# Projections of an attention stage split by token halves over two steps of TensorE, and half of the value products one step later

## The chip, the cores and the metric

The kernel runs on one core of one Trainium2 chip. The metric is the device time of one execution in microseconds. Runs of the same kernel are spread by some tenths of a per cent.

## The reference, cut to what matters

One transformer layer with 16 sequences of 256 tokens and 128 channels. The normalised rows go through attention with compressed queries and keys and, beside it, through a mixture of eight experts of which each token takes two; both are added to the input.

```python
xn = layernorm(x)                                   # 16 x 256 x 128
kv_c = rms(xn @ W_kv) * g_kv                        # rank 32
q_c  = xn @ W_q                                     # rank 64
k = concat(heads(kv_c @ W_kdec, 8), rope(heads(xn  @ W_krope, 32)))
q = concat(heads(q_c  @ W_qdec, 8), rope(heads(q_c @ W_qrope, 32)))
v = heads(kv_c @ W_vdec, 8)                         # 16 heads
out = x + softmax(causal(q @ k.T / sqrt(40))) @ v @ W_o + experts(xn)
```

What the change touches is the making of `q` and `k` (the projections with the rotation behind them) and the product of probabilities and values.

## The kernel before, in words

The program is written by hand for five engines. Each engine has its own list of instructions, in order, and waits on semaphores for the others. There are two large stages: attention, up to about 480 us of the span, and the experts after it. The change lies in attention alone.

Attention runs in beats `t` = 0 to 71 of four steps `s` each (`beats()`, line 552). All engines walk through the same beats and steps, and in each step every engine puts out what is due. Work is cut into 64 groups of four heads of one sequence, four groups a sequence. Group `g` starts with its projection in beat `g` and goes through a pipeline of later beats. In even groups the projection makes the queries of eight heads, in odd groups the keys and the values. One group does this:

- `project(g)` on TensorE, at the end of step 0 of beat `g` (lines 1641 and 1904). It has two halves of 128 tokens, `j` = 0 and 1, in two PSUM banks (`prs[:, 0]`, `prs[:, 1]`). An even group has two matmuls for each half, an odd group five. The last one raises `s_pfill`. Ahead of it stand waits: for the rotation of the group before (`s_turned`), for the values read (`s_v`), and in some beats for the router or for small products that used the same banks.
- `rotate(g)` on VectorE, first in step 1 (line 1229): one product of 128 x 640 with the cosines, for both halves. Then comes the row maximum of step 1, and behind it `rotate_turned(g)` (line 1235), two products with the sines; the last raises `s_turned`.
- GpSimd adds the two parts (line 789, step 2), ScalarE rounds (line 1009, next beat), GpSimd takes the low part (line 794), and TensorE turns the heads in four lots, one in each step from step 3 of the next beat on (`turn_parted`, line 1683; each four transposes, line 1691). ScalarE copies each lot out of PSUM (line 982).
- Scores are made twice, one head a step. First `scores_for_max` (line 1695), whose row maximum VectorE takes (`head_max`, line 1244, the reduction of line 1248); then `head_scores` (line 1721), whose exponential ScalarE takes (line 976).
- `group_values(g)` on TensorE (line 1734): eight matmuls of a group's probabilities and values. For an even group it stands in step 0 of beat `g` + 7, an odd beat; for an odd group in step 2 of beat `g` + 6, the same beat (`values_at`, line 119).

The scores for the maximum, the lots of turned heads, the turned maxima, and two units of the output projection share a ring of three PSUM banks, in the order in which TensorE makes them (`units_at`, line 130; `B_BANKS`, line 149). Unit `k` waits until unit `k` - 3 has been read (`bank_free`, line 1636). In a step the scores for the maximum come first and the turned heads second. So the turned heads of step 1 go into the bank of the scores of step 0.

In one step TensorE does, in this order: the scores for the exponential, the scores for the maximum, four transposes, and then what is due only in some steps: values, the turning of a pair of groups' output (step 0 of even beats), the projection, the turned maxima (step 2), small products of later sequences (step 2 of even beats), the output projection (step 3 of beats 4n+2). The small products (`small_rows`, line 1784, matmul of line 1792), the turned stacks (line 1796) and the router's count (line 1818) use the same two PSUM banks as the projection and wait for `s_turned` of the beat they are in.

VectorE has other work in between: the norm of the next rows, the small products' second half and the router's parts, all in step 3, and in step 0 the division of a pair's output (lines 1274 and 1278) and the adding of the output projection to the rows (line 1553).

Of the kernel before, what the change touches and what calls it, by code (L numbers as in the profile page):

```python
# [11 lines left out]
ALU = mybir.AluOpType  # L12
# [3 lines left out]
P = 128  # L16
B, T, C = 16, 256, 128
NT = T // P
TILES = B * NT
H, DC, DR = 16, 8, 32  # L20
D = DC + DR
# [19 lines left out]
PER = H // HG  # L41
NG = B * PER
STEPS = 4
PH = 2 * HG
ROW = PH * D
# [3 lines left out]
HL_SLOTS, X_SLOTS, P_SLOTS = 3, 3, 2 * HG  # L49
# [8 lines left out]
def group(g):  # L58

    return 0 <= g < NG  # L60
# [58 lines left out]
def values_at(t, s):  # L119

    if (t, s) == (LAST - 3, 1):
        return NG - 2
    if s == 0 and group(t - 7) and (t - 7) % 2 == 0 and t - 7 < NG - 2:
        return t - 7
    if s == 2 and group(t - 6) and (t - 6) % 2 == 1:
        return t - 6
    return None
# [94 lines left out]
def at_least(eng, sem, value):  # L222

    if value <= 0:
        return
    eng.wait_ge(sem, value)
# [17 lines left out]
def build(nc, x, W_kv, g_kv, W_kdec, W_vdec, W_q, W_qdec, W_krope, W_qrope, W_o,  # L244
# [8 lines left out]
    with ExitStack() as ctx:  # L253
# [3 lines left out]
        def sem(name):  # L257
            return ctx.enter_context(nc.semaphore(name))
# [11 lines left out]
        wkr = sb("wkr", [P, 2, H, DR], F32R)  # L270
        wqa = sb("wqa", [2 * RQ, H, D], F32R)
        wqb = sb("wqb", [2 * RQ, H, D], F32R)
        wkv = sb("wkv", [3 * RKV, 2, H, DC], F32R)
# [11 lines left out]
        r = [sb(f"rot_{n}", [P, NT, ROW], F32) for n in range(2)]  # L285
# [9 lines left out]
        xhl = [w[:, 2 * T * n:2 * T * (n + 1)].rearrange("p (a t) -> p a t", a=2)  # L295
               for w, n in ((wb1[1], 0), (wb1[1], 1), (wb2[1], 0))]
# [6 lines left out]
        qsT = sb("qsT", [2 * RQ, NT, P], F32R)  # L303
        ksT = [sb(f"ksT_{n}", [3 * RKV, NT, P], F32R) for n in range(2)]
# [50 lines left out]
        cos_t = table[:, 0:NT * ROW].rearrange("p (j c) -> p j c", c=ROW)  # L355
# [19 lines left out]
        prs = PR[:, :].rearrange("p (j c) -> p j c", j=NT)  # L375
# [63 lines left out]
        s_rfill = sem("first_rows_turned")  # L439
        s_sfill = sem("first_small_done")  # L440
        s_kfill = sem("first_stacks_turned")
        s_pfill = sem("projections_done")
        s_turned = sem("projections_rotated")
        s_v = sem("values_ready")
# [2 lines left out]
        s_lo = sem("heads_low_ready")  # L447
# [673 lines left out]
        def _(dve):  # L1121
            V = nc.vector
# [103 lines left out]
                steps.need()  # L1226
                V.tensor_scalar(rs[:, :], ss[:, :], 1.0 / RKV, RMS_EPS, ALU.mult, ALU.add).then_inc(s_ms, 1)

            def rotate(g):

                dve.wait_ge(s_pfill, g + 1)
                at_least(dve, s_lo, g - 1)
                V.tensor_tensor(r[g % 2][:, :, :], prs[:, :, 0:ROW], cos_t, ALU.mult)  # L1233

            def rotate_turned(g):

                rope_part = prs[:, :, 0:ROW].rearrange("p j (h d) -> p j h d", d=D)[:, :, :, DC:D]
                turned = t2[g % 2][:, :, :].rearrange("p (j h) d -> p j h d", j=NT)
                hh = DR // 2
                V.tensor_tensor(turned[:, :, :, 0:hh], rope_part[:, :, :, hh:DR], sin_t[:, :, :, 0:hh], ALU.mult)  # L1240
                V.tensor_tensor(turned[:, :, :, hh:DR], rope_part[:, :, :, 0:hh], sin_t[:, :, :, hh:DR], ALU.mult)\  # L1241
                    .then_inc(s_turned, 1)
# [265 lines left out]
            dve.wait_ge(s_rope, 16)  # L1508
            for t, s in beats():
                if s == 1 and group(t):  # L1510
                    rotate(t)
                g = begun(t, s, NEG_AT + 1)
                if g is not None:
                    low_max(g)
                g, n = staged(t, s, MAX_AT)
                if g is not None:
                    head_max(g, n)
                    if n == HG - 1:
                        negative_max(g)
                if s == 1 and group(t):  # L1520
                    rotate_turned(t)
                if (t, s) == (0, 3):
                    small_products(1, small[1])
                if (t, s) == (1, 3):
                    normalise(2)
                if (t, s) == (2, 3):
                    preset_values(V_SLOTS - 1, V_SLOTS)
                if (t, s) == (3, 3):
                    rows_low(2)
                if (t, s) == (4, 3):  # L1530
                    list_constants()
                b = batch_at(t, -4)
                if s == 3 and b is not None:
                    small_products(b, small[b])
                    assert small[b].n == SMALL_STEPS, small[b].n
                b = rows_at(t)
                if s == 3 and b is not None:
                    rows_low(b)
                if s == 3 and pair_at(t) == NG // 2 - 1:
                    dve.wait_ge(s_pv, NG)  # L1540
                    dve.wait_ge(s_bk, NG // 2 - 1)
                    V.tensor_copy(heads_out[:, :], PV_PS[:, 0:T]).then_inc(s_ev, 1)
                if s == 0 and pair_at(t - 1) is not None:
                    norm_pair(pair_at(t - 1))
                b = batch_at(t, -9)
                if s == 3 and b is not None:
                    normalise(b)
                if s == 0 and added_batch(t) in range(B - 1):
                    b = added_batch(t)
                    k = UNIT_NO[b, ("w",)]  # L1550
                    dve.wait_ge(s_bfill, k + 1)
                    at = slice(b * NT, (b + 1) * NT)
                    V.tensor_tensor(xres[:, at, :], B_PS[bank_of(k)][:, 0:T].rearrange("p (j c) -> p j c", j=NT),
                                    xres[:, at, :], ALU.add).then_inc(s_bfree[bank_of(k)], 1)
                for q, part in router_parts_at(t, s):
                    router(q, part)
                if (t, s) in LIST_AT:
                    next(listing, None)
# [73 lines left out]
        def _(pe):  # L1632
# [5 lines left out]
                if k >= B_BANKS:  # L1638
                    pe.wait_ge(s_bfree[bank_of(k)], freed(k - B_BANKS))

            def project(g):

                b, first = g // PER, 8 * (g % PER // 2)
                heads = slice(first, first + PH)
                at_least(pe, s_turned, g)
                at_least(pe, s_v, g // 2 * 2)
                if g == 0:
                    pe.wait_ge(s_wsplit, 5)
                    pe.wait_ge(s_smT, 1)
                    pe.wait_ge(s_xl, 1)  # L1650
                    pe.wait_ge(c_a, 2)
                if g == 1:
                    pe.wait_ge(s_wsplit, 6)
                    pe.wait_ge(s_smT, 2)
                if g == PER:
                    pe.wait_ge(s_smT, 4)
                    pe.wait_ge(s_xl, 2)
                b_x, b_s, b_k = rows_at(g - 1), batch_at(g - 1, -4), batch_at(g - 1, -2)
                if b_x is not None:
                    pe.wait_ge(s_xl, b_x + 1)  # L1660
                if b_s is not None:
                    pe.wait_ge(c_a, b_s * SMALL_STEPS + 2)
                if b_k is not None:
                    pe.wait_ge(s_smT, 2 * (b_k + 1))
                if group_at(g - 1, POS_AT) is not None:
                    pe.wait_ge(s_posr, group_at(g - 1, POS_AT) + 1)
                for j in range(NT):
                    ps = prs[:, j, 0:ROW]
                    if g % 2 == 0:
                        mm(ps, qsT[:, j, :], wqa[:, heads, :], start=True, stop=False, skip_group_check=True)  # L1670
                        ins = mm(ps, qsT[:, j, :], wqb[:, heads, :], start=False, stop=True, skip_group_check=True)
                        continue
                    ps = ps.rearrange("p (h d) -> p h d", d=D)
                    xh, xl = (xhl[b % X_SLOTS][:, a, j * P:(j + 1) * P] for a in range(2))
                    mm(ps[:, :, DC:D], xh, wkr[:, 0, heads, :], start=True, stop=False, skip_group_check=True)  # L1675
                    mm(ps[:, :, DC:D], xh, wkr[:, 1, heads, :], start=False, stop=False, skip_group_check=True)
                    mm(ps[:, :, DC:D], xl, wkr[:, 0, heads, :], start=False, stop=True, skip_group_check=True)
                    mm(ps[:, :, 0:DC], ksT[b % 2][:, j, :], wkv[:, 0, heads, :], start=True, stop=True, skip_group_check=True)
                    ins = mm(prs[:, j, ROW:ROW + PH * DC], ksT[b % 2][:, j, :], wkv[:, 1, heads, :],  # L1679
                             start=True, stop=True, skip_group_check=True)  # L1680
                ins.then_inc(s_pfill, 1)

            def turn_parted(g, i):

# [186 lines left out]
            for t, s in beats():  # L1871
# [29 lines left out]
                    group_values(values_at(t, s))  # L1901
                if s == 0 and pair_at(t - 1) is not None:
                    turn_pair(pair_at(t - 1))
                if s == 0 and group(t):
                    project(t)
                g = begun(t, s, NEG_AT)
                if g is not None:
                    turn_maxima(g)
# [106 lines left out]
```

## Time and profile before

| | |
|---|---|
| median of 3 runs | 688.34 us (686.59 to 688.40) |
| profiled execution | 686.96 us, span 685.2 us, granted clock 0.990 |
| PE (TensorE) busy | 640.0 us, 93% |
| DVE (VectorE) busy | 527.4 us, 77% |
| ACT (ScalarE) busy | 527.2 us, 77% |
| POOL (GpSimd) busy | 425.4 us, 62% |

Shares of busy time are means over the whole span. The stage of attention has its own; a stretch of it is shown below. PEld is TensorE's loading of weights, which runs beside its matmuls. Ends of matmuls are modelled, so the start of the weight loads is the surer mark for when TensorE goes on to the next thing. In the waits, "issue" is time in which the engine waited for nothing that the profile shows. A step of TensorE begins with the weight load of line 1728.

### The profile page before, as it was taken

The page shows a single profiled execution, that of the slowest core. Times are in us where ns is not written, and L with a number is a line of the kernel's source. Part 1 is how long each engine was busy: PE and PEld are TensorE (multiplying, and loading weights), DVE is VectorE, ACT ScalarE, POOL GpSimd, SP SyncE. Part 2 cuts the span into 40 slices and gives each one's busy share as a digit, 9 for nine tenths or more (in the row PEclk, how much of TensorE's full clock was granted, in tenths as well). Part 3 has the DMA queues.
Part 4 walks back from the last instruction along what each step waited for, and adds up shares of the span by engine and source line. Part 5 has one row for each costly group of instructions (what it writes and reads, how often), then busy time and mean ns, then how long its engine had stood idle before and what let it go on. Part 6 is the DMA issues. An engine that isn't in the chain of part 4 may idle for free.

```text
span 685.2 us, 16441 instructions
## 1 busy us (share of the span) xinstructions
PE 640.0 (93%) x5478; PEld 550.1 (80%) x5478; DVE 527.4 (77%) x1338; ACT 527.2 (77%) x1070; POOL 425.4 (62%) x435
## 2 busy tenths in 40 slices
PE   4789999899999999999999999987999999999994
PEld 3778888788888888888888888875788888888883
DVE  7677787777778876768777788765879977788895
ACT  3678888888888888888788888873877777777772
POOL 4878776797887888878787675850000001755783
PEclk9999999999999999999999999998999999999998
DMA  6303213032132130202120100334458777888653
GB/s 174 114 3 109 72 41 111 27 100 87 38 122 67 58 117 10 93 30 64 61 68 14 35 13 19 95 123 152 156 193 247 238 245 240 299 274 275 212 148 88
DMA packets 51969, 79.37 MB, mean 116 GB/s; under 512 B 6305, under 2 KB 31886, under 8 KB 51886
## 3 DMA queue, kind: packets, MB, share of 16 engines
q1 hardware_dynamic: 47358, 69.82, 31.8%
q0 software_dynamic: 4096, 8.40, 4.4%
q8 instruction: 45, 0.74, 0.5%
q14 instruction: 38, 0.31, 0.1%
q10 hardware_dynamic: 432, 0.10, 0.1%
HBM read 47.82 MB, written 29.88 MB: 113 GB/s over the span
## 4 chain that ended last, share of the span: by engine, by line
PE 62%; DVE 12%; POOL 11%; ACT 6%; issue 6%; DMA 1%; POOLq 0%; DVEq 0%; ACTq 0%; SPq 0%
PE bank L1691 7%; PE bank L1952 7%; PE projections L1861 5%; PE bank L1861 5%; PE bank L1742 4%; PE bank L1728 4%; PE bank L1956 3%; POOL QK L903 3%; PE bank L1731 3%; PE bank L1706 3%; PE bank L1709 3%; PE projections L1675 2%; DVE mx L1248 2%; POOL heads_parted L794 2%; ACT QK L982 2%
## 5 line engine op out<-in xcount | busy, mean ns | idle before, releaser
L982 ACT ACTIVATE QK<-bank 120x512 fp32r<-120x512 f32 x256 | 155.0, 607 | 21.3 <-PE bank L1691 15.8
L976 ACT ACTIVATE prob<-bank 128x384 f32<-128x384 f32 x256 | 128.0, 501 | 52.9 <-PE bank L1731 52.9
L903 POOL DMA_INDIRECT QK<-expert_outs,out_at x64 | 67.4, 1053 | 149.4 <-DMA expert_outs<-prob 130.8
L1248 DVE TENSOR_REDUCE mx<-bank 128x3 f32<-128x384 f32 x256 | 140.9, 551 | 21.0 <-PE bank L1709 19.7
L1691 PE MATMUL bank<-identr,heads_parted 128*120 128x128 f32 x1024 | 135.6, 257 | 9.1 <-POOL heads_parted L794 5.4
L794 POOL TENSOR_TENSOR heads_parted<-rot,heads_parted 128x640 fp32r<-128x640 f32 x64 | 99.9, 1561 | 35.3 <-ACT heads_parted L1009 34.9
L1691 PEld LDWEIGHTS bank<-identr,heads_parted 128*120 128x120 f32 x1024 | 104.6, 139 | 15.8 <-POOL heads_parted L794 6.3
L1586 DVE TENSOR_TENSOR QK<-vaug,QK 128x512 fp32r<-128x512 f32 x124 | 86.1, 697 | 28.8 <-ACT QK L1100 25.7
L789 POOL TENSOR_TENSOR rot<-rot,t 128x512 f32<-128x512 f32 x64 | 82.2, 1284 | 24.2 <-DVE t L1241 24.0
L1706 PE MATMUL bank<-QK 120*128 120x256 f32 x256 | 93.1, 364 | 3.2 <-DVE mx L1248 2.3
L1728 PE MATMUL bank<-QK 122*128 122x256 f32 x256 | 89.5, 350 | 3.2 <-DMA QK<-mT 3.0
L1009 ACT ACTIVATE heads_parted<-rot 128x1280 fp32r<-128x1280 f32 x64 | 82.3, 1286 | 2.1 <-POOL rot L789 2.0
L851 POOL DMA_INDIRECT expert_rows<-xn,place_of x64 | 65.0, 1016 | 21.4 <-issue 10.9
L1233 DVE TENSOR_TENSOR rot<-projections,rope_table 128x640 f32<-128x640 f32 x64 | 52.5, 821 | 32.6 <-PE projections L1679 30.7
L1731 PE MATMUL bank<-identb,mask_qk 128*128 128x256 bf16 x256 | 73.3, 286 | 0.0
L1709 PE MATMUL bank<-mask_qk,identb 128*128 128x256 bf16 x256 | 73.0, 285 | 0.0
L1729 PE MATMUL bank<-QK 122*128 122x128 f32 x256 | 57.1, 223 | 0.0
L1707 PE MATMUL bank<-QK 120*128 120x128 f32 x256 | 57.0, 223 | 0.0
L1706 PEld LDWEIGHTS bank<-QK 120*128 120x128 f32 x256 | 51.5, 201 | 5.1 <-ACT QK L982 3.4
L1728 PEld LDWEIGHTS bank<-QK 122*128 122x128 f32 x256 | 48.8, 191 | 5.2 <-DMA QK<-mT 3.1
L1266 DVE TENSOR_TENSOR mT<-bank,mT 4x256 fp32r<-4x256 f32 x64 | 26.4, 412 | 30.2 <-ACT mT L990 29.8
L1707 PEld LDWEIGHTS bank<-QK 120*128 120x128 f32 x256 | 49.4, 193 | 0.0
(253 smaller groups left out, 1579.9 us busy)
## 6 DMA issues: line engine op xcount, KB each, us to landing
wb<-weight_parts SPq DMA_DIRECT2D x46, 512.0 KB, 4.8
weight_parts<-wb SPq DMA_DIRECT2D x18, 512.0 KB, 3.3
rot<-expert_rows SPq DMA_DIRECT2D x23, 256.0 KB, 4.3
expert_outs<-prob SPq DMA_DIRECT2D x23, 256.0 KB, 4.9
xn<-in_L_ffn_W SPq DMA_DIRECT2D x16, 256.0 KB, 3.8
xn_parts<-wb SPq DMA_DIRECT2D x16, 256.0 KB, 2.8
heads_parted<-xn_parts SPq DMA_DIRECT2D x8, 512.0 KB, 5.0
expert_rows<-zeros SPq DMA_DIRECT2D x15, 256.0 KB
```

The source lines that it names most:

```text
L794: nc.gpsimd.tensor_tensor(low_of(g), rotated(g), high_of(g)[:, :, 0:D], ALU.subtract).then_inc(s_lo, 1)
L903: nc.gpsimd.indirect_dma_start(out=gy[:, t, k, :], out_offset=None, in_=outs_d[0:READY[q] * SLOTS, :], in_offset=bass.IndirectOffsetOnAxis ...
L976: act_f(prob[:, g % 2 * HG + n, :], ST_PS[n % 2][:, 0:3 * P], ACT.Exp, scale=SCALE).then_inc(s_exp, 1)
L982: act_f(stacked(g, i), B_PS[bank_of(k)][0:KQ, :].rearrange("p (h t) -> p h t", h=HG), ACT.Copy)\
L1248: V.tensor_reduce(mx[:, g % 2, 0:3, n], B_PS[bank_of(k)][:, 0:3 * P].rearrange("p (a c) -> p a c", a=3), AX.X, ALU.max, negate=True).then_ ...
L1586: V.tensor_tensor(aparts[:, m % 2, 1, c, :], act[c], high, ALU.subtract).then_inc(s_alo, 1)
L1691: ins = nc.tensor.transpose(B_PS[bank_of(k)][0:KQ, n * P:(n + 1) * P].bitcast(F32R), parted(g)[:, j * PH + 2 * n + odd, :], identr[:, :])
L1706: mm(ps[:, 0:T], q[:, P:T], kk, start=True, stop=False, skip_group_check=True)
L1707: mm(ps[:, T:3 * P], q[:, 0:P], kk[:, 0:P], start=False, stop=False, skip_group_check=True)
L1709: mm(diag, identb[:, :], mask_qk[:, :].unsqueeze(1).to_broadcast([P, 2, P]), start=False, stop=True, skip_group_check=True).then_inc(s_bfi ...
L1728: mm(ps[:, P:3 * P], k[:, 0:P], q, start=True, stop=False, skip_group_check=True)
L1731: mm(diag, mask_qk[:, :], identb[:, :].unsqueeze(1).to_broadcast([P, 2, P]), start=False, stop=True, skip_group_check=True).then_inc(s_st, 1)
```

## The change

Both halves of a projection become instructions of their own. The first half stands at the end of step 0 as before, with all the waits; the second half stands at the end of step 1, with no wait. Each raises a semaphore (`s_phalf`, `s_pfill`). On VectorE the product with the cosines is split in the same way: the first half first in step 1, the second behind the row maximum of step 1 and ahead of the products with the sines. The values of even groups move from step 0 to step 1 of the same beat, ahead of the second half of the projection. The number of matmuls and what each computes stay; VectorE has one instruction more for each group.

```diff
 def values_at(t, s):
-    if s == 0 and group(t - 7) and (t - 7) % 2 == 0 and t - 7 < NG - 2:
+    if s == 1 and group(t - 7) and (t - 7) % 2 == 0 and t - 7 < NG - 2:
         return t - 7
...
-            def rotate(g):
-
-                dve.wait_ge(s_pfill, g + 1)
-                at_least(dve, s_lo, g - 1)
-                V.tensor_tensor(r[g % 2][:, :, :], prs[:, :, 0:ROW], cos_t, ALU.mult)
+            def rotate(g, j):
+
+                dve.wait_ge((s_phalf, s_pfill)[j], g + 1)
+                if j == 0:
+                    at_least(dve, s_lo, g - 1)
+                V.tensor_tensor(r[g % 2][:, j, :], prs[:, j, 0:ROW], cos_t[:, j, :], ALU.mult)
...
                 if s == 1 and group(t):
-                    rotate(t)
+                    rotate(t, 0)
...
                 if s == 1 and group(t):
+                    rotate(t, 1)
                     rotate_turned(t)
...
-            def project(g):
-
-                b, first = g // PER, 8 * (g % PER // 2)
-                heads = slice(first, first + PH)
+            def may_project(g):
+
                 at_least(pe, s_turned, g)
                 at_least(pe, s_v, g // 2 * 2)
...
-                for j in range(NT):
...
-                ins.then_inc(s_pfill, 1)
+
+            def project(g, j):
+
+                b, first = g // PER, 8 * (g % PER // 2)
+                heads = slice(first, first + PH)
+                if j == 0:
+                    may_project(g)
+                ps = prs[:, j, 0:ROW]
+                if g % 2 == 0:
+                    mm(ps, qsT[:, j, :], wqa[:, heads, :], start=True, stop=False, skip_group_check=True)
+                    mm(ps, qsT[:, j, :], wqb[:, heads, :], start=False, stop=True, skip_group_check=True)\
+                        .then_inc((s_phalf, s_pfill)[j], 1)
+                    return
...
+                mm(prs[:, j, ROW:ROW + PH * DC], ksT[b % 2][:, j, :], wkv[:, 1, heads, :],
+                   start=True, stop=True, skip_group_check=True).then_inc((s_phalf, s_pfill)[j], 1)
...
-                if s == 0 and group(t):
-                    project(t)
+                if s < NT and group(t):
+                    project(t, s)
```

## Rows read from the trace of the kernel before

**Rows 1.** Windows, 50 to 440 us: length, busy us (instructions), clock, DMA
```profile
50.00:440.00 390.00, 374.51 (x3945) 331.35 (x3937) 299.80 (x847) 327.92 (x716) 309.26 (x303) 1.00 0.19 62
```

**Rows 2.** Waits, 50 to 440 us: who waited for whom; us, times, longest
```profile
ACT prob L976 <- PE bank L1731: 41.2, 56, 1.3
...
PEld projections L1792 <- issue: 7.7, 13, 0.6
...
PEld bank L1691 <- ACT QK L982: 4.0, 12, 0.4
...
PE bank L1762 <- ACT QK L982: 3.3, 12, 0.6
```

**Rows 3.** Timeline of beat 25, weight loads: start, length in us, instruction, idle before
```profile
174.63 0.19 PEld L1728 LDWEIGHTS bank<-QK 122*128 122x128 f32 x1
...
175.71 0.16 PEld L1742 LDWEIGHTS bank<-prob,vaug 128*32 128x32 f32 x8
...
176.50 0.19 PEld L1675 LDWEIGHTS projections<-wkr,wb 128*128 128x128 f32 x1 [0.20 <-issue]
...
177.65 0.19 PEld L1728 LDWEIGHTS bank<-QK 122*128 122x128 f32 x1
...
177.95 0.20 PEld L1706 LDWEIGHTS bank<-QK 120*128 120x128 f32 x1
...
178.26 0.42 PEld L1691 LDWEIGHTS bank<-identr,heads_parted 128*120 128x120 f32 x4
178.62 0.19 PEld L1728 LDWEIGHTS bank<-QK 122*128 122x128 f32 x1
```

**Rows 4.** Timeline of beat 25, VectorE
```profile
176.69 0.55 DVE L1248 TENSOR_REDUCE mx<-bank 128x3 f32<-128x384 f32 x1
177.88 0.82 DVE L1233 TENSOR_TENSOR rot<-projections,rope_table 128x640 f32<-128x640 f32 x1 [0.64 <-PE projections L1679]
```

**Rows 5.** Timeline of beat 28, VectorE and weight loads
```profile
197.70 0.56 DVE L1248 TENSOR_REDUCE mx<-bank 128x3 f32<-128x384 f32 x1
...
198.31 0.38 PEld L1691 LDWEIGHTS bank<-identr,heads_parted 128*120 128x120 f32 x4 [0.16 <-DVE mx L1248]
```

**Rows 6.** Timeline of beats 29, 33 and 37: first loads of steps, first maximum
```profile
202.58 0.19 PEld L1728 LDWEIGHTS bank<-QK 122*128 122x128 f32 x1
...
204.91 0.56 DVE L1248 TENSOR_REDUCE mx<-bank 128x3 f32<-128x384 f32 x1
...
230.60 0.19 PEld L1728 LDWEIGHTS bank<-QK 122*128 122x128 f32 x1
...
233.40 0.55 DVE L1248 TENSOR_REDUCE mx<-bank 128x3 f32<-128x384 f32 x1
...
234.87 0.19 PEld L1728 LDWEIGHTS bank<-QK 122*128 122x128 f32 x1
...
258.15 0.19 PEld L1728 LDWEIGHTS bank<-QK 122*128 122x128 f32 x1
...
259.77 0.55 DVE L1248 TENSOR_REDUCE mx<-bank 128x3 f32<-128x384 f32 x1
```

**Rows 7.** Timeline of beat 31: steps 0 and 2, the rows' addition
```profile
216.72 0.19 PEld L1728 LDWEIGHTS bank<-QK 122*128 122x128 f32 x1
...
218.82 0.42 DVE L1553 TENSOR_TENSOR xres<-bank,xres 128x256 f32<-128x256 f32 x1
...
221.07 0.19 PEld L1728 LDWEIGHTS bank<-QK 122*128 122x128 f32 x1
```

**Rows 8.** Timeline of beat 20, VectorE, and the load that waits for it
```profile
143.58 0.81 DVE L1233 TENSOR_TENSOR rot<-projections,rope_table 128x640 f32<-128x640 f32 x1
144.31 0.55 DVE L1248 TENSOR_REDUCE mx<-bank 128x3 f32<-128x384 f32 x1
...
145.50 0.41 DVE L1241 TENSOR_TENSOR t<-projections,rope_table 128x256 f32<-128x256 f32 x1
...
146.03 0.54 PEld L1792 LDWEIGHTS projections<-wsm,wb 128*128 128x128 f32 x4 [0.59 <-issue]
```

More of the change, by code:

```diff
@@ L441, in build @@
         s_kfill = sem("first_stacks_turned")
+        s_phalf = sem("first_half_projected")
         s_pfill = sem("projections_done")
@@ L1666, in project @@
                     pe.wait_ge(s_posr, group_at(g - 1, POS_AT) + 1)
-                for j in range(NT):
[L1668 to L1680, printed above, removed]
@@ L1681, in project @@
-                ins.then_inc(s_pfill, 1)
+            def project(g, j):
[9 more added lines that the diff above has]
+                    return
+                ps = ps.rearrange("p (h d) -> p h d", d=D)
+                xh, xl = (xhl[b % X_SLOTS][:, a, j * P:(j + 1) * P] for a in range(2))
+                mm(ps[:, :, DC:D], xh, wkr[:, 0, heads, :], start=True, stop=False, skip_group_check=True)
+                mm(ps[:, :, DC:D], xh, wkr[:, 1, heads, :], start=False, stop=False, skip_group_check=True)
+                mm(ps[:, :, DC:D], xl, wkr[:, 0, heads, :], start=False, stop=True, skip_group_check=True)
+                mm(ps[:, :, 0:DC], ksT[b % 2][:, j, :], wkv[:, 0, heads, :], start=True, stop=True, skip_group_check=True)
+                mm(prs[:, j, ROW:ROW + PH * DC], ksT[b % 2][:, j, :], wkv[:, 1, heads, :],
+                   start=True, stop=True, skip_group_check=True).then_inc((s_phalf, s_pfill)[j], 1)
```

## The prediction

> **What bounds the kernel now.** I read the windows view first, then the waits, then single beats in the timeline. In the steady stretch from 50 to 440 us, TensorE is busy 374.5 of 390 us, every other engine under 85% [rows 1]. So this stage goes at TensorE's pace, and the change moves only this stage: 64 projections and 31 of the value products. It adds no matmul and takes none away. What counts is therefore whether TensorE's waits grow or shrink, and there are only some 15 us of them to win. The reader should see two kinds. Twice in four beats TensorE waits for VectorE's rotation, for instance 7.7 us before the small products (L1792). Smaller ones are for ScalarE's copies out of the ring of three PSUM banks [rows 2].
>
> The beat looks like this (beat 25, weight loads) [rows 3]. Step 0 starts at 174.63, the values follow 1.08 us later, the projection at 1.87, step 1 at 3.02 and step 2 at 3.99. A bare step is 0.97 us; in it the second scores' first load is at +0.30 and the four transposes at +0.61, and the next thing follows 0.36 after those. Values with their gap take 0.79 (175.71 to 176.50), the projection 1.15, half of it 0.575. So step 0 of an odd beat is three steps long, and step 1 is bare. The four transposes of step 1 write the ring bank that the scores of step 0 filled and VectorE's row maximum (L1248) reads: three units apart, three banks.
>
> **Odd beats after an even one with small products (t = 4n+1).** After the change step 0 is 0.97 + 0.11 of gap + 0.575 = 1.66 us long (without the gap 1.55), and the transposes of step 1 want their bank at 1.66 + 0.61 = 2.27 instead of 3.63. The bank is free when VectorE's maximum of step 0 is done, and that queues behind the small products and the router's parts, whose start hangs on work of the beat before, which isn't moved. In beat 25 it ends at 176.69 + 0.55 = 2.61 after the beat's start [rows 4]. Today nobody notices: VectorE then idles 0.64 us for the projection. What a late maximum costs is seen in beat 28: it ends at 198.26, the transposes' load starts at 198.31 [rows 5], 0.05 us later. The same wait will be paid in odd beats. Steps 0 and 1 together then take: end of the maximum + 0.05 + 0.36 transposes + 0.11 gap + 0.79 values + 0.575 half projection = that end + 1.885. Today they take 3.99.
> - Beat 25: 2.61 + 1.885 - 3.99 = 0.50. Four beats of this kind (9, 25, 41, 57): 2.0.
> - Beat 29, with a bigger router part: the maximum ends at 2.89 [rows 6], so 0.78; three (13, 29, 45): 2.4.
> - Beat 33, with the router's read of the places: it ends at 3.35, so 5.235 against 4.27 today, 0.97 [rows 6]; three (17, 33, 49): 2.9. Here the first half also waits for the router's read of bank 0, which until now the values covered; it lies on VectorE ahead of the same maximum and is inside the same bound.
> - Beat 37, without a router part: 2.17, so 0.07 [rows 6]; four (21, 37, 53, 61), some a little later: 0.5.
>
> Sum 7.8. Without the latency and the gap it would be 14 x 0.16 less, 5.6; with another gap ahead of the early projection 14 x 0.11 more, 9.3.
>
> **The other odd beats (t = 4n+3).** Here the second scores of step 1 need the bank of the output projection, which VectorE adds to the rows (L1553) after the maximum. In beat 31 that ends at 218.82 + 0.42 = 2.52 after the start [rows 7]. The scores would want it at about 1.66 + 0.36 + 0.30 = 2.32 (0.36 is a wait that step 0 has already: 4.35 for the two steps against 3.99). From the release on: 0.05 + (0.97 - 0.30) + 0.11 + 0.79 + 0.575 = 2.195, so 4.715 against 4.35: 0.36. Nine beats from 11 to 51 are of this kind, by their own ends of L1553 0.33 on the mean: 3.0. The rest have the release early: nothing. Bounds 1.6 (again 0.16 each less) and 4.5 (0.16 more).
>
> **Even beats.** The maximum of step 0, the norm, then the rotation, the maximum of step 1, the negative maximum and the two turned products follow on VectorE without idle but for the negative maximum's own wait; TensorE's small products wait for the last (145.50 + 0.41, load at 146.03) [rows 8]. The rotation there isn't waiting for the projection: its row has no idle before it. So an earlier first half buys nothing, and the order of VectorE's work adds one instruction. Its price from durations of 0.81 us for 640 columns and 0.41 for 256: 1.04 ns a column and 0.14 fixed, of which the next one overlaps 0.08 (143.58 + 0.81 against 144.31): 0.06 is left. It meets 13 + 13 even beats with a wait for the rotation, and one early: 27 x 0.06 = 1.6. Bounds: 0, and 0.14 each, 3.8.
>
> The Trainium skill (Perfetto Trace Analysis, section Optimizing Scalar/DVE Operations) puts about 125 ns of busy time on each VectorE instruction that reads PSUM. By that page the term would be an estimated 3.4. The trace has 0.14 of fixed duration, 0.08 of it overlapped [rows 8], and is what I take.
>
> **What costs nothing.** The second half of the rotation waits for the end of step 1, and head maxima of step 2, GpSimd's addition and ScalarE's value read stand behind it. From 177.88 against 177.65 the wake-up takes 0.23, then 0.40 + 0.33 + 0.41: the turned products are done 1.37 after step 2 starts. Step 2 of an odd beat also holds values and is at least 0.97 + 0.11 + 0.79 = 1.87 long, so the maximum behind them (0.55, overlapping 0.08) ends at 1.84, before step 3 wants its bank at +0.30. The even groups' values still stand on TensorE ahead of the scores of step 2, whose exponentials reuse their probabilities; their own exponentials ended three steps before. No DMA, nothing on SP's or GpSimd's queue is moved. ScalarE's 41.2 us of idle before exponentials [rows 2] get shorter, which buys nothing while TensorE leads.
>
> **Sum.** 7.8 + 3.0 + 1.6 = 12.4 us. The eight beats before 50 us and the tail I take at nothing, bounded by 1.5 both ways (0.2 a beat, the step of one short wait). The profiled execution took 686.96 us with a span of 685.2, so 699.4; its time lies 1.4 under the median of the runs, within their spread. Own range: 686.96 + 5.6 + 1.6 + 0 - 1.5 = 692.7 to 686.96 + 9.3 + 4.5 + 3.8 + 1.5 = 706.1.
>
> **Rivals.**
> - *The rotation is released sooner in even beats.* The 7.7 us of L1792's wait go, the odd beats' 10.8 stay: 690. It would need VectorE to be free when the first half lands, 1.6 us into the beat; in beat 20 the rotation starts only at 143.58, 2.4 us into it, and in a full queue. Chance 0.08. The Trainium skill, in the page and section named above, speaks for it: where Vector isn't saturated but makes other engines wait, breaking instructions up may finish work sooner. The rows show that the wait is for a queue, which a split lengthens.
> - *The ring waits don't bite*, since the maximum of step 0 comes earlier than now: only the 0 to 1.6 of the even beats are left, 688. It decides at 2.1 us after the beat's start; ten of fourteen lie at 2.5 and beyond, and their cause isn't moved. Chance 0.06, no change.
> - *Faster: ScalarE, fed more evenly, gets ahead*, so that TensorE's waits for its copies (4.0 + 3.3) [rows 2] go, and the ring waits don't come: 679.7. The place is beats 4n+2 and step 0 of 4n+3. It needs ScalarE to enter beat 4n+2 ahead of now; but step 3 of 4n+1 is bare before and after, and ScalarE waits for TensorE's scores in it either way. Chance 0.05.
> - *VectorE becomes the bound of even beats.* If the second half landed after the maximum of step 1 was read, the turned products would slip by up to half a microsecond in 26 beats: 13 more, 712. By the steps the second half lands at about 1.6 + 1.3 + 0.2 = 3.1 us, the maximum ends no earlier than that. Chance 0.07.
>
> **How the numbers follow.** My forecast holds 0.74. Together with the first rival 0.82 lie in 689 to 706. What a measurement can tell from no change is about 0.3%, 2.1 us: slower 0.74 + 0.08 + 0.07 = 0.89, the same 0.06, faster 0.05.
>
> **What would show it.** Right: in odd beats 4n+1 the load of L1691 in step 1 starts 0.05 us after the maximum of step 0 ends, with idle put down to it; the waits view has a new sum of some 8 us there and some 3 before L1706; steps 0 and 1 of beat 25 take 4.5 us; L1792's wait is unchanged or 0.06 longer. Wrong: steps 0 and 1 still take 3.99, or L1792's wait is gone, or VectorE's maximum of step 0 moves against the beat's start.

## The result, and the profile after

The changed kernel takes 694.88 us (median of 4 runs, 694.61 to 695.12) against 687.84 us for the kernel before (4 runs on the same chip, 686.59 to 688.40): ratio 1.0105, 95% interval 1.0087 to 1.0122. It is slower, by 7.0 us where 12.4 were forecast. The profiled execution took 694.93 us with a span of 693.2, 8.0 more than that of before.

The busy time of each engine in the steady stretch, from the windows view (columns as in [rows 1]):

```profile
50.00:440.00 390.00, 371.05 (x3879) 324.48 (x3879) 294.76 (x878) 319.08 (x700) 301.33 (x297) 1.00 0.19 60
```

TensorE is busy 371.05 of the same 390 us, and not 374.51 [rows 1]: it issues 3879 matmuls there and not 3945, with the granted clock at 1.00 in both. So it waits more. The waits of the same stretch say for whom (us in total, times, longest):

```profile
ACT prob L977 <- PE bank L1738: 54.1, 58, 1.3
...
PEld projections L1799 <- issue: 9.3, 13, 1.0
...
PEld projections L1683 <- issue: 9.0, 32, 0.9
...
PEld bank L1698 <- DVE mx L1250: 6.1, 13, 0.7
...
PE projections L1683 <- DVE rank L1353: 2.5, 3, 0.8
...
PEld bank L1713 <- DVE xres L1556: 1.6, 6, 0.3
...
PE bank L1769 <- ACT QK L983: 0.4, 1, 0.4
```

and in the kernel before:

```profile
PEld bank L1691 <- DVE mx L1248: 2.4, 5, 0.7
```

L1698 is the transposes (L1691 before), L1250 the head maximum, L1713 the second scores (L1706, those for the maximum), L1556 the addition to the rows (L1553), L1799 the small products, L1683 the projection, L1353 the router's read of the places, L1769 a unit of the output projection (L1762). The wait of the transposes for the maximum is 6.1 us, and was 2.4 in the kernel before: 4.8 of the 6.1 lie in step 1 of ten beats 4n+1, where there was none, and the rest in step 1 of beats 12, 28 and 44. The wait for L1556 is new. The three waits of the projection for the router's read are those of beats 17, 33 and 49. ScalarE's idle ahead of exponentials is 54.1 us instead of 41.2 [rows 2]: it now waits for a TensorE that is late. L1799's wait didn't shrink: 9.3 against 7.7.

Beat 25 of the changed kernel, weight loads and VectorE's maximum (start, length, instruction, idle before), beside [rows 3, 4]:

```profile
176.92 0.19 PEld L1735 LDWEIGHTS bank<-QK 122*128 122x128 f32 x1
...
177.89 0.19 PEld L1683 LDWEIGHTS projections<-wkr,wb 128*128 128x128 f32 x1
...
178.47 0.19 PEld L1735 LDWEIGHTS bank<-QK 122*128 122x128 f32 x1
...
179.80 0.38 PEld L1698 LDWEIGHTS bank<-identr,heads_parted 128*120 128x120 f32 x4 [0.64 <-DVE mx L1250]
180.25 0.16 PEld L1749 LDWEIGHTS bank<-prob,vaug 128*32 128x32 f32 x8
...
181.60 0.19 PEld L1735 LDWEIGHTS bank<-QK 122*128 122x128 f32 x1
```
```profile
177.95 0.44 DVE L1222 CAST qs<-smt 128x128 fp32r<-128x128 f32 x1
...
179.19 0.55 DVE L1250 TENSOR_REDUCE mx<-bank 128x3 f32<-128x384 f32 x1
```

Step 0 is 178.47 - 176.92 = 1.55 us long. The transposes of step 1 start 0.06 us after the maximum of step 0 ends (179.19 + 0.55 = 179.74), and their idle is put down to it. Steps 0 and 1 take 4.68 us instead of 3.99.

I measured all steps of all beats in both traces, from one first load of L1735 (L1728) to the next. Beats 4n+1 lose 8.16 us in steps 0 and 1. Beats 4n+3 lose 3.36: 2.68 in the later ones, and 0.68 in beat 7, where the projection, ahead of which no values stand now, waits 0.5 us for VectorE to take the low part of a later sequence's rows (L1145). Beats 4n lose 0.25 in all their steps, beats 4n+2 gain 1.8. Step 3 is 0.95 us shorter in each of beats 17 and 64 and 0.28 in beat 41, in all of which TensorE waited for GpSimd's parts, and 0.19 in beat 61, where no wait is listed: 2.4 in all. Beat 65, in the tail, is 0.7 longer; its transposes wait 0.66 us for the maximum, as in beats 4n+1. The few beats at the start differ by some tenths: 8.0 to the last step of attention, and nothing after it.

### The profile page after: what moved, and what is told of

Read it like the earlier page. It is cut to its first block, busy times and chain, and to the rows that moved or that the text cites. A ratio compares the mean times of both kernels' runs of the same rounds, so it can differ in the third digit from the quotient of the medians.

```text
span 693.2 us, 16505 instructions
## 1 busy us (share of the span) xinstructions
PE 643.0 (93%) x5478; PEld 549.0 (79%) x5478; DVE 530.2 (76%) x1402; ACT 525.3 (76%) x1070; POOL 424.8 (61%) x435
## 4 chain that ended last, share of the span: by engine, by line
PE 62%; DVE 17%; ACT 6%; issue 6%; POOL 5%; DMA 2%; SPq 0%; DVEq 0%; POOLq 0%; ACTq 0%
PE bank L1959 7%; PE bank L1698 7%; PE projections L1868 6%; PE bank L1868 5%; PE bank L1749 5%; DVE mx L1250 4%; PE bank L1963 3%; PE bank L1735 3%; PE bank L1738 3%; POOL QK L904 2%; PE bank L1713 2%; DVE rot L1235 2%; PE bank L1716 2%; PE bank L1752 2%; PE projections L1683 2%
## 5 line engine op out<-in xcount | busy, mean ns | idle before, releaser
L1250 DVE TENSOR_REDUCE mx<-bank 128x3 f32<-128x384 f32 x256 | 141.0, 551 | 23.3 <-PE bank L1716 22.1
L1698 PE MATMUL bank<-identr,heads_parted 128*120 128x128 f32 x1024 | 135.1, 257 | 10.5 <-DVE mx L1250 5.1
L1698 PEld LDWEIGHTS bank<-identr,heads_parted 128*120 128x120 f32 x1024 | 103.9, 138 | 18.0 <-DVE mx L1250 8.1
L1713 PE MATMUL bank<-QK 120*128 120x256 f32 x256 | 93.1, 364 | 2.1 <-ACT QK L983 0.8
L1735 PE MATMUL bank<-QK 122*128 122x256 f32 x256 | 89.1, 348 | 3.5 <-DMA QK<-mT 3.2
L1235 DVE TENSOR_TENSOR rot<-projections,rope_table 128x320 f32<-128x320 f32 x128 | 61.9, 484 | 29.0 <-PE projections L1687 27.3
L1713 PEld LDWEIGHTS bank<-QK 120*128 120x128 f32 x256 | 51.3, 201 | 4.9 <-DVE xres L1556 1.6
L1735 PEld LDWEIGHTS bank<-QK 122*128 122x128 f32 x256 | 49.1, 192 | 5.6 <-DMA QK<-mT 3.7
L1736 PEld LDWEIGHTS bank<-QK 122*128 122x128 f32 x256 | 49.3, 193 | 0.0
```

Of the source, the lines that this page charges most:

```text
L1250: V.tensor_reduce(mx[:, g % 2, 0:3, n], B_PS[bank_of(k)][:, 0:3 * P].rearrange("p (a c) -> p a c", a=3), AX.X, ALU.max, negate=True).then_ ...
L1698: ins = nc.tensor.transpose(B_PS[bank_of(k)][0:KQ, n * P:(n + 1) * P].bitcast(F32R), parted(g)[:, j * PH + 2 * n + odd, :], identr[:, :])
L1713: mm(ps[:, 0:T], q[:, P:T], kk, start=True, stop=False, skip_group_check=True)
L1735: mm(ps[:, P:3 * P], k[:, 0:P], q, start=True, stop=False, skip_group_check=True)
L1736: mm(ps[:, 0:P], k[:, P:T], q[:, P:T], start=False, stop=False, skip_group_check=True)
```

## The experiments

My theory: a first maximum that ends 2.2 to 3.3 us after the start of an odd beat was free as long as projection and values both stood ahead of step 1; with half of one and the whole of the other gone, the transposes of step 1 wait for it. A rival: moving the values costs by itself, or the split does.

### The parts alone

**The split alone**: the changed kernel with the values back in step 0.

```diff
-    if s == 1 and group(t - 7) and (t - 7) % 2 == 0 and t - 7 < NG - 2:
+    if s == 0 and group(t - 7) and (t - 7) % 2 == 0 and t - 7 < NG - 2:
```

> The changed kernel with the values of even groups back in step 0; the projection stays split. Ring theory (the four transposes of step 1 wait for the row maximum of step 0, because step 0 lost 1.4 us of cover): step 0 of odd beats is 0.97 + 0.11 + 0.79 + 0.575 = 2.45 us, the bank is wanted at 3.06 and no maximum ends later than that but one or two of the router's; the wait for VectorE's maximum falls from 6.1 to about 2.4 us, steps 0 and 1 of beat 25 take 3.99 again, and the time is 688 (687 to 690: before, plus up to 1.6 for VectorE's extra instructions). Rival (the split itself costs: one more VectorE instruction a beat, more boundaries on TensorE): still 694 to 695.

Measured: 685.29 us against 686.78 (ratio 0.9978, 0.9963 to 0.9993), below the expected 687 to 690. Beats 4n+1 and 4n+3 are as before (-0.05 us each), beat 25 with 2.45 + 1.55 = 4.00. So the split alone costs nothing that shows; of the 1.7 us by which its profiled execution is shorter, 1.2 lie in the tail.

**The values alone**: the same line, the other way, in the kernel before.

> The kernel before with only the values of even groups moved to step 1; projection and rotation whole. Ring theory: step 0 of odd beats is 0.97 + 0.11 + 1.15 = 2.23 us, the bank wanted at 2.84; beats like 25 and all beats 4n+3 pay nothing, beats like 29 about 0.1, and beats 17, 33 and 49 about 0.9 each, since their projection waits for the router's read that the values had covered: 690.8 (689.5 to 692). Rival (the split costs): as before, 687.8. Second rival (the late values themselves cost, by probabilities or output turned later): 694 or more.

Measured: 688.07 us, ratio 1.0021 (1.0007 to 1.0035), below the expected range. Beats 4n+1 lose 3.28 us, nearly all of it in the three with the router's read of the places (0.92, 0.74, 0.92) and those like beat 29 (0.20 each). The place was right; 2.2 us came back in later steps (0.92 in step 3 of beat 17, 0.2 in beats 14, 30 and 46), which I hadn't counted. Beat 7 loses its 0.68 us here too, and not with the split alone: that loss is the moved values'.

The two and the changed kernel fall in line. In beat 25 the transposes of step 1 want their bank 0.61 us into that step: at 3.63 us before, 3.06 with the split, 2.74 with the moved values, 2.16 with both. The maximum ends at 2.6 to 2.8 in all four. Only in the last kernel is the bank wanted well before that. That is also why the parts don't add: -1.5 and +1.3 alone, +7.0 together.

### The causes taken away

**The first maximum ahead of the rest**: in the changed kernel VectorE's small products after the second one, and the router's parts of those beats, run behind the first maximum.

```diff
-SPREAD = ((8, 3), (10, 3), (11, 3), (12, 3), (13, 3), (14, 2), (14, 3), (16, 3), (17, 3), (18, 3))
-DENSE = ((8, 3), (9, 3), (10, 0), (10, 3), (11, 0), (11, 2), (11, 3), (12, 3), (13, 0), (13, 3))
+SPREAD = ((9, 0), (10, 3), (11, 3), (13, 0), (13, 3), (14, 2), (14, 3), (16, 3), (17, 3), (18, 3))
+DENSE = ((9, 0), (9, 3), (10, 0), (10, 3), (11, 0), (11, 2), (11, 3), (12, 3), (13, 0), (13, 3))
...
+                if b < 2:
+                    small_rest(b, steps)
+
+            def small_rest(b, steps):
...
+                if s == 0 and batch_at(t - 1, -4) is not None:
+                    b = batch_at(t - 1, -4)
+                    small_rest(b, small[b])
```

`small_rest` is what `small_products` did after its two additions; the last three lines stand behind `head_max`.

> The changed kernel with VectorE's order altered and nothing else: the tail of the small products (squares, cast, sum, mean) and two router parts that stood in step 3 of beats 4n go behind the row maximum of step 0 of the next beat. Ring theory: that maximum ends about 1.5 us after the beat's start instead of 2.2 to 2.9, so the 8.1 us that beats 4n+1 lost go nearly all, and the router's read in beats 17, 33, 49 comes 0.8 earlier; what beats 4n+3 lost (2.7) stays: 687.3 (686 to 690.5; the upper end if GpSimd's stacks, now fed 0.6 later, hold up the turned heads). Rival (the split or the late values cost in themselves): 694 to 695, since both are as in the changed kernel.

Measured: 691.93 us, ratio 1.0079 (1.0058 to 1.0101): the expected 687.3 (at most 690.5) was missed. The mechanism was not. Weight loads and maximum of beat 25 in this kernel (L1743, L1706, L1255 are its first scores, transposes, maximum):

```profile
176.01 0.19 PEld L1743 LDWEIGHTS bank<-QK 122*128 122x128 f32 x1
...
178.17 0.42 PEld L1706 LDWEIGHTS bank<-identr,heads_parted 128*120 128x120 f32 x4
...
180.01 0.19 PEld L1743 LDWEIGHTS bank<-QK 122*128 122x128 f32 x1
```
```profile
176.93 0.56 DVE L1255 TENSOR_REDUCE mx<-bank 128x3 f32<-128x384 f32 x1
```

The maximum ends at 1.48, the transposes start at 2.16 with no idle, and steps 0 and 1 take 4.00. The loss of all beats 4n+1 goes from 8.16 to 0.42 us. But against the changed kernel beats 4n+2 lose 3.9 us, most in 14, 30 and 46 (0.8 to 1.0 each). VectorE and GpSimd in beat 30, first of the changed kernel, then of this one:

```profile
214.18 0.40 DVE L1318 TENSOR_TENSOR tables<-tables,tri 128x512 bf16<-128x512 bf16 x1
...
215.08 0.56 DVE L1250 TENSOR_REDUCE mx<-bank 128x3 f32<-128x384 f32 x1
```
```profile
212.61 1.28 POOL L790 TENSOR_TENSOR rot<-rot,t 128x512 f32<-128x512 f32 x1
```
```profile
211.82 1.26 DVE L1323 TENSOR_TENSOR tables<-tables,tri 128x512 bf16<-128x512 bf16 x1
...
213.57 0.56 DVE L1255 TENSOR_REDUCE mx<-bank 128x3 f32<-128x384 f32 x1
```
```profile
210.72 0.81 POOL L823 TENSOR_SCALAR xn<-xres,mv,rstd 128x128 f32<-128x128 f32 x1
211.50 1.29 POOL L790 TENSOR_TENSOR rot<-rot,t 128x512 f32<-128x512 f32 x1
```

The router's multiply (L1318, L1323) takes 0.40 us where GpSimd is idle, and 1.26 beside GpSimd's addition: it ends 0.29 us after the addition does. GpSimd's work for the stacks, which waits for the small products that now come later, and what follows it are later here: its addition starts 0.23 us after the beat does and not 1.02 ahead of it, and so falls on the multiply. So the maximum of beat 30 ends at 2.86 us instead of 2.01.

The same order in the kernel before, as a control:

> Control: the same alteration of VectorE's order on the kernel before. Ring theory: there the step 0 of 3.02 us covers the maximum anyway, so it gives nothing but the 0.4 us that three projections wait for the router: 687.4 (686.3 to 689). Rival (this order is better or worse in itself): about 8 less than before, 680, or more than 690.

Measured: 688.01 us, ratio 1.0014 (1.0000 to 1.0028). There was no wait to take away: beats 4n+1 gain 0.3 us, beats 4n+2 lose 1.5 (in beat 30 the multiply takes 1.16 us beside the addition, and 0.78 in the kernel before).

**The rows' addition ahead of the maximum**, for beats 4n+3: the block with L1556 is moved up, ahead of `head_max` in step 0.

```diff
+                if s == 0 and added_batch(t) in range(B - 1):
...
+                    V.tensor_tensor(xres[:, at, :], B_PS[bank_of(k)][:, 0:T].rearrange("p (j c) -> p j c", j=NT),
+                                    xres[:, at, :], ALU.add).then_inc(s_bfree[bank_of(k)], 1)
                 g, n = staged(t, s, MAX_AT)
                 if g is not None:
                     head_max(g, n)
```

> The changed kernel with one order swapped on VectorE: in step 0 of beats 4n+3 the add that empties the bank of the output projection (w-bank) runs ahead of the first head maximum and not behind it. Theory (the 3.4 us lost in beats 4n+3 are the second scores of the step waiting for that bank, because the first step of TensorE is now short): in beat 31 the bank comes free at 2.1 and not 2.57 us after the beat's start, the scores start at once, and the next hold is the first maximum, 0.4 us later than now; so 0.24 us less in some 8 beats, about 2 us: 692.9 (691.8 to 694.2), and beats 4n+3 lose 1 to 1.5 us instead of 3.4. Rival (the loss is the projection's second half or the values, whatever the bank): no change, 694.9.

Measured: 691.13 us, ratio 1.0066 (1.0048 to 1.0084), a little below the expected range. Beats 4n+3 lose 0.8 us against the kernel before, instead of 3.4: 2.6 came back, more than the 2 expected, and of what is left 0.68 is beat 7, which doesn't wait for this bank. In beat 31:

```profile
221.34 0.42 DVE L1522 TENSOR_TENSOR xres<-bank,xres 128x256 f32<-128x256 f32 x1
221.67 0.55 DVE L1250 TENSOR_REDUCE mx<-bank 128x3 f32<-128x384 f32 x1
```
```profile
221.85 0.20 PEld L1713 LDWEIGHTS bank<-QK 120*128 120x128 f32 x1
...
222.27 0.38 PEld L1698 LDWEIGHTS bank<-identr,heads_parted 128*120 128x120 f32 x4
```

The addition ends 0.09 us before the second scores want their bank, and these start without idle; in the changed kernel they waited:

```profile
222.66 0.41 DVE L1556 TENSOR_TENSOR xres<-bank,xres 128x256 f32<-128x256 f32 x1
```
```profile
223.13 0.19 PEld L1713 LDWEIGHTS bank<-QK 120*128 120x128 f32 x1 [0.32 <-DVE xres L1556]
```

The beat's gain is 0.32 us, not my 0.24: the transposes start 2.63 us after its start, 0.05 after the maximum. The profiled execution of this kernel gives 1.2 us of it back in the tail: in beat 67 the first scores wait 4.48 us for the DMA that brings the turned maxima (QK<-mT), against 3.29 in the changed kernel. That wait is 3.15 to 4.48 us in the profiles looked at; what sets it, no run shows.

### Two versions that use the split

**Rotation ahead of the negative maximum**: the split alone, and in step 1 VectorE's second half of the rotation stands between the maximum and the negative maximum.

```diff
                     head_max(g, n)
-                    if n == HG - 1:
-                        negative_max(g)
                 if s == 1 and group(t):
                     rotate(t, 1)
+                if g is not None and n == HG - 1:
+                    negative_max(g)
+                if s == 1 and group(t):
                     rotate_turned(t)
```

> The split with the values of even groups back in step 0 (the first experiment's kernel, 685.3), and VectorE multiplies the second half of the projection ahead of the negative maximum, so that the 0.24 us for which the latter waits are filled. Theory (in even beats the matmuls of the next rows or stacks wait for the rotated projections to be read out, 0.5 to 0.8 us in each of 13 beats 4n): each of the 13 beats 4n gains 0.24 us, some beats 4n+2 too, 3 to 5 us: 681.3 (680 to 682.5), faster than the kernel before (686.8). Rival (the negative maximum, 0.24 us later, holds the turn of the maxima on TensorE as long): no change, 685.3.

Measured: 680.63 us against 686.98, ratio 0.9913 (0.9896 to 0.9931), faster than both. Beat 40 in the split alone, VectorE and the small products:

```profile
281.32 0.55 DVE L1250 TENSOR_REDUCE mx<-bank 128x3 f32<-128x384 f32 x1
282.10 0.16 DVE L1261 TENSOR_REDUCE mx<-mx 128x4 f32<-128x8 f32 x1 [0.24 <-DVE mx L1250]
282.18 0.48 DVE L1235 TENSOR_TENSOR rot<-projections,rope_table 128x320 f32<-128x320 f32 x1
```
```profile
283.44 0.53 PEld L1799 LDWEIGHTS projections<-wsm,wb 128*128 128x128 f32 x4 [0.66 <-issue]
```

and with the new order (L1800 is the small products):

```profile
277.20 0.55 DVE L1250 TENSOR_REDUCE mx<-bank 128x3 f32<-128x384 f32 x1
277.66 0.48 DVE L1235 TENSOR_TENSOR rot<-projections,rope_table 128x320 f32<-128x320 f32 x1
278.06 0.15 DVE L1261 TENSOR_REDUCE mx<-mx 128x4 f32<-128x8 f32 x1
```
```profile
278.99 0.53 PEld L1800 LDWEIGHTS projections<-wsm,wb 128*128 128x128 f32 x4 [0.33 <-issue]
```

VectorE's idle of 0.24 us is gone: the rotation starts 0.46 us after the maximum does and not 0.86, and the small products wait 0.33 us instead of 0.66. That is 4.5 us over the beats 4n, and 2.0 over the beats 4n+2, where the turned stacks wait for the same rotation. 1.6 us are lost again in beat 67, 0.6 of it in the wait for the DMA; the profiled spans differ by 4.5 (683.5 and 679.0).

A rival is left untested: the new order without the split. In the kernel before the negative maximum has the same idle of 0.24 us ahead of it (beat 25, for instance), and one of the two turned products could have been put there. How much of the gain needs the split is therefore not shown.

**The norm behind the rotation**, in beats 4n:

> As the one before, and in beats 4n VectorE's norm of a pair (reciprocal and multiply, 0.5 us) runs behind the rotation and not ahead of it. Theory: what is left of the wait of the rows' matmuls for the rotation (0.26 us in 10 beats, 0.5 in the three with a router part) goes: 4 us more, 677.3 (676 to 680). Rival: ScalarE or the next step's maxima, which the norm now delays, hold TensorE instead: 681.

Measured: 679.29 us, ratio 0.9892 (0.9869 to 0.9915). That lies in the expected range, but the medians differ by 1.3 us and not by 4, the interval overlaps that of the version before, and the profiled spans are 679.1 and 679.0. So the 4 us didn't come. Beat 40 shows why:

```profile
276.98 0.49 DVE L1235 TENSOR_TENSOR rot<-projections,rope_table 128x320 f32<-128x320 f32 x1
277.59 0.56 DVE L1250 TENSOR_REDUCE mx<-bank 128x3 f32<-128x384 f32 x1
278.24 0.49 DVE L1235 TENSOR_TENSOR rot<-projections,rope_table 128x320 f32<-128x320 f32 x1
```

With the norm away VectorE arrives early and waits for TensorE, before the maximum (0.12 us) and before the second half (0.09): the half is projected only then. The beats 12, 28 and 44, with a router part ahead, gain 0.28 us in step 2 of the 0.5 expected there; most others gain 0.03 of 0.26. Most of both kinds lose 0.1 in step 3, whose second scores now start 0.05 us after a maximum that stands behind the norm.

### VectorE beside GpSimd

**A probe**, appended behind the last read-out of the changed kernel:

> The changed kernel with instructions appended behind its last read-out, whose results nothing uses: eight of the router's VectorE multiplies (bf16) alone, eight beside four of GpSimd's adds, then eight copies (128x128, f32 to fp32r) alone and sixteen beside three of GpSimd's indirect-DMA scatters. Theory (VectorE's fast forms lose their speed while GpSimd works on its own operands): the multiply takes 0.40 us alone and 0.75 to 1.3 us beside an add; the copy 0.22 us alone and 0.4 to 0.5 us where the end of a scatter falls. Rival (the longer times are queueing or the records): 0.40 and 0.22 us throughout.

In the one execution of this kernel, a multiply alone, one beside GpSimd's additions, and a copy at the end of a scatter, with GpSimd's own rows:

```profile
688.80 0.43 DVE L1661 TENSOR_TENSOR tables<-tables,tri 128x512 bf16<-128x512 bf16 x1
```
```profile
694.35 1.37 DVE L1661 TENSOR_TENSOR tables<-tables,tri 128x512 bf16<-128x512 bf16 x1
```
```profile
705.62 0.43 DVE L1659 CAST qs<-smt 128x128 fp32r<-128x128 f32 x1
```
```profile
692.66 5.59 POOL L916 TENSOR_TENSOR rot<-rot,t 128x512 f32<-128x512 f32 x4 [9.42 <-DVE ss L1667]
...
705.06 0.96 POOL L921 DMA_INDIRECT expert_rows<-xn,place_of  x1 [0.30 <-issue]
```

Twelve of the sixteen multiplies take 0.42 us; the four that begin during one of GpSimd's four additions take 1.37 each and end 0.28 us after that addition does. The copy takes 0.23 us; the three that begin 0.3 to 0.4 us before a scatter ends take 0.35, 0.45 and 0.43 and end 0.02 to 0.03 us after it. The rival (records or queueing) falls.

## Why the prediction was right in sign and place, and too big

- **Odd beats 4n+1** were the bulk, as forecast: 8.16 us against 7.8. By kinds, beat 29 lost 0.77 (forecast 0.78), beat 33 0.76 (0.97, and 17 and 49 0.95), beat 25 0.70 (0.50), beat 37 0.29 (0.07). The last two are too small by one omission: I took the maximum of beats 25 and 37 where the trace of before has it, 2.61 and 2.17 after the start [rows 4, 6]; it now ends at 2.83 and 2.41. VectorE's copy ahead of it (L1222) takes 0.44 us instead of 0.22, since it now ends with GpSimd's scatter, as in the probe. So the queue "whose start hangs on work of the beat before, which isn't moved" was itself longer by 0.2 us. In beat 33 it is the other way round: there the copy took 0.41 us before and takes 0.22 now, and the maximum ends at 3.16 and not 3.35. In beats 17, 33 and 49 the wait that is listed is that of the projection for the router's read, 0.8 us each. In beat 33 the transposes then start 0.06 us after the maximum without idle; the prediction had the two inside one bound, and the sum held.
- **Odd beats 4n+3**: the nine beats with a late L1556 lost 2.65 us against 3.0, through the bank that it releases; the added-first experiment took 2.6 of it away. Beat 7 lost another 0.68 through its projection's wait for L1145. The prediction had the beats before 50 us at nothing.
- **The even beats** are the term that failed in sign for half of them. A typical beat 4n lost 0.05 to 0.07, as the extra instruction was priced. By the Trainium skill's 125 ns (Perfetto Trace Analysis, Optimizing Scalar/DVE Operations) it would be an estimated twice that; the trace has 0.06. But beats 4n+2 gained 1.8 us where 0.8 was to be lost. In beats 14, 30 and 46 (0.9 us of it) the shift of VectorE's work against GpSimd's freed the router's multiply: 0.40 us in the row of beat 30 above, and before the change

```profile
210.08 0.78 DVE L1316 TENSOR_TENSOR tables<-tables,tri 128x512 bf16<-128x512 bf16 x1
```

beside GpSimd's addition, so that the first maximum ended at 2.38 and not 2.01. Beat 50 gained 0.44 in the same way (another router multiply, 0.75 us before and 0.27 after), beat 18 lost 0.3; in beat 42 (0.3) TensorE had waited 0.5 us for ScalarE's copy ahead of L1762, and the moved half of the projection now fills that wait; the gain of beat 10, 0.3 too, I have not traced. These beats are 2.6 of the 4.4 us by which the sum was too big.
- **"What costs nothing"** left out that a late TensorE gives waits for GpSimd time to pass: 2.4 us came back in step 3 of beats 17, 41, 61 and 64, most of it where TensorE had waited for the parted heads, less the 0.7 of beat 65. I had named a bound of 1.5, and for the start and the tail alone. So the odd beats, 11.5 us against 10.8, were right by the mechanism; that the total still came out in the range, with 4.2 us given back elsewhere, is owed to the range's width.
- **The signs.** The transposes of step 1 start 0.06 us after the maximum, and steps 0 and 1 of beat 25 take 4.68 us where 4.5 were named. The new waits are smaller than named: 4.8 us for the maximum and not 8, mostly since three beats wait at the projection instead, and 1.6 before the second scores and not 3. One sign of being wrong came too: the maximum of step 0 moved against the beat's start, by 0.2 to 0.3 us in beats 21, 25, 37 and 41, through the copy.
- **The rivals.** The rotation was not released sooner in even beats (L1799's wait 9.3 us), nor did VectorE become the bound there. ScalarE didn't get ahead: of TensorE's waits for its copies the 4.0 us stayed; the 3.3 fell to 0.4, since the moved half of the projection now stands in their place, which gained 0.3 us in beat 42 and 0.2 in beat 54. What I said of the first rival, that "an earlier first half buys nothing", holds for the order as built: the first half of the rotation is early, then the negative maximum's wait of 0.24 us stands ahead of the second. With this order changed, split and order together are worth 0.9%. The rule of the Trainium skill in the same section, that breaking instructions up may finish work sooner, agrees with that kernel, in which a piece fills idle time of VectorE; the split alone gave 0.2%, and the order alone wasn't run.

## What to carry to other kernels

When work is taken from in front of a step, list for each resource of that step when it comes free and when it will now be wanted; slack that two pieces of work give together may be enough for moving either, and not for both. A piece split off paid here where it filled an engine's idle time, so look for that gap first, and ask whether a whole instruction could fill it as well. Where two engines disturb each other, a shift of a few tenths of a microsecond decides what a step costs, both ways, and a sum over beats should have an allowance for it.

## What the runs showed of the hardware that I had not expected

A VectorE multiply on bf16 tiles in SBUF (128x512) that begins while GpSimd's tensor addition runs gets hardly on before the addition is over: it takes 0.42 us alone and ends 0.28 to 0.29 us after the addition's end: in the probe (1.37 us), in beat 30 of the kernel before (0.78) and in that of the first-maximum experiment (1.26). The page Trainium Architecture — The Big Picture of the Trainium skill (section What this means for kernel authors) names one shared port pair of the two engines, an exclusive lock rather than a split of bandwidth; these ends agree with it.

The copy from f32 to fp32r (128x128) is held only by the end of an indirect DMA's issue on GpSimd: 0.23 us alone and in the scatter's earlier part, 0.35 to 0.45 where it would have ended in the scatter's last 0.2 us. One that begins 0.05 us before the end, in beat 29 of the changed kernel, takes 0.22. Why at the end alone, no run shows.
